# A two-layer graph attention kernel: the first layer's shift taken from 512 rows, its first chunk mixed in f32 beside the preparation, and the second layer's tables built chunk by chunk inside the first layer

## The chip, the core and the metric

The kernel runs on one core of a Trainium2 chip. The metric is the device time of one execution in microseconds (us). Of three runs of the kernel before, the median is 755.94 us (754.74 to 757.03).

## What is computed

Two graph attention layers over 4096 nodes with 128 features, each with a layer norm, a relu and a residual.

```python
def layer0(hidden, adj, W, b):              # hidden = relu(layernorm(x))
    e = einsum('knd,md->knm', hidden * W[k], hidden) + b[k]
    e = leaky_relu(e, 0.2)
    alpha = where(adj == k + 1, e[k], -9e15)        # k = 0..3
    return softmax(alpha, -1) @ hidden
def layer1(input, adj, W, a):               # input = relu(layernorm(x))
    h = input @ W
    e = (h @ a1)[:, None] + (h @ a2)[None, :]
    e = where(e > 0, e, 0.2 * e)
    e = where(adj > 0, e, -9e15)
    return elu(softmax(e, 1) @ h)
x = x + layer0(relu(layernorm(x)), adj, W0, b0)
x = x + layer1(relu(layernorm(x)), adj, W1, a)
```

The drawn adj holds only 0 and 1 and is sparse (at most 122 neighbours of 4096).

## The kernel before

The 4096 rows are 32 tiles of 128. A chunk is 512 output rows (C = 8 chunks), and within a chunk the 4096 source rows are taken in K = 16 pairs of two tiles. Each engine has its own instruction stream, written out by hand, with semaphores between them, so the order in each stream is the order in the code.

**Preparation.** x arrives in four loads. VectorE takes mean and variance (norm_stats), ScalarE the root (make_std), VectorE the reciprocal (norm). Per group g of four tiles ScalarE makes h (make_h, L627, "hold<-xs"), TensorE transposes it (turn_h), ScalarE keeps the high half in f16 and squares it (keep_turned, L633 and L635), TensorE sums the squares (sum_rho), and VectorE keeps the low half and the maximum (low_turned, max_rho). From the largest rho of all rows set_shift bounds every logit; this shift goes into the exponentials. Only then come the logits, since logits(0) waits for all eight maxima.

**Layer one.** For each pair p, `logits(p)` makes 512 x 256 logits in f16 high and low parts (three matmuls a tile, L435 to L437) and adds the mask with four small matmuls (L439). ScalarE `exps(p)` takes two exponentials of 1024 columns (steep and gentle, L650 and L651), VectorE `larger(p)` the larger (L886), `high(p)` casts it to f16 (L891) and `lower(p)` takes the rest (L895). `mix(p)` follows three pairs behind (LAG = 3) with 24 f16 matmuls (L465 to L468). Every fourth pair (is_whole) isn't split but mixed in f32 with 8 matmuls (L463, recorded as 16). At pair 15 one bf16 matmul each adds the small base from `thirds` (L472). mask blocks of two pairs are converted from int32, one half by ScalarE (L643) and one by POOL (L392), out of a ring of three adj loads, and stored to DRAM for layer two. During chunk 0 VectorE also splits h (split_h) and TensorE sums h (sum_h, 64 matmuls).

**Closing a chunk.** `close(c, step)`, six steps in the pairs 4 to 9 of the next chunk, divides, adds x, takes the statistics and makes u = relu(x - mean); TensorE transposes u (turn_u) and projects it on W1 with a1 and a2 (project), ScalarE keeps the result for all 32 tiles in hWx (keep_hW). rstd is multiplied in later.

**The seam.** After chunk 7: its closing, the root of all variances (with two loads of ScalarE's function table), its transposes and projection; then t and s for all rows, their maxima spread with matmuls, the exponentials k_col, the row s through DRAM into all partitions.

**Layer two.** For pair (c, q) ScalarE makes two relus of s + t (L731), VectorE two comparisons with the transposed mask ("sides", over L1029 and under L1030, a ring of eight), and TensorE sums each side with a table of 2 x 129 columns (high and low half of k_col times h): 16 matmuls of 258 columns a pair (L538 and L540), each output tile j in a bank of its own. The tables are made in chunk 0: fill (L1010), table_high on ScalarE (L722), table_low (L1016), two pairs ahead of their use. `scale_u` and `add_v` join the two sums at pair 5 of the next chunk, `close1` ends a chunk. The flag, a sum of checks (the bounds on shift, norm of W1, denominators), decides at the end whether a slow general branch is run.

Of the kernel before, what the change touches and what calls it, by code (L numbers as in the profile page):

```python
# [6 lines left out]
ALU = mybir.AluOpType  # L7
# [17 lines left out]
SPAN0 = 13.0  # L25
TOP1 = 11 * math.log(2.0)
SPAN1 = 9.0
NORM1 = 900.0
# [9 lines left out]
JOIN_G, HIGH_G, LOW_G = 5, 8, 10  # L38
CLOSE = 4
TURN_U, KEEP_U, PROJECT, KEEP_HW = 9, 13, 13, 1  # L40
SUM_H = 12
WHOLE = 4
ROUND = 2
TOTALS_AT = 3
KEEP_TOTALS = 11


def two_layer_graph_attention(nc, x, adj, w0, b0, w1, a1, out):
# [15 lines left out]
    with ExitStack() as ctx:  # L64
# [15 lines left out]
        hold = sb("hold", [P, T * (HF + HC // 2)], F32)  # L80
        hs = hold[:, 0:T * HF].rearrange("p (t c) -> p t c", c=HF)
        hcat = hold[:, T * HF:T * (HF + HC // 2)].bitcast(F16).rearrange("p (t c) -> p t c", c=HC)
# [10 lines left out]
        u_part = sb("u_part", [P, CB, HT], F32)  # L93
        num = sb("num", [P, CB, TC], F32)
        u = sb("u", [P, CB, D], F32)
        uT = sb("uT", [P, CW], F32)
        hWx = sb("hWx", [P, T, HX], F32)
        tables = hold[:, 0:T * HT].bitcast(F16).rearrange("p (s t c) -> p s t c", s=2, c=HT)
# [4 lines left out]
        ones_h = sb("ones_h", [P, P], F16)  # L103
# [18 lines left out]
        std = sb("std", [P, T], F32)  # L122
        rstd = sb("rstd", [P, T], F32)
        nmr = sb("nmr", [P, T], F32)
        eps = sb("eps", [P, 1], F32)
        unused = sb("unused", [P, 1], F32)
        most = sb("most", [P, GROUPS + 4], F32)
        shift = sb("shift", [P, 12], F32)
        oks = sb("oks", [P, T + 3], F32)
        ok_sum = sb("ok_sum", [P, 1], F32)  # L130
        den = sb("den", [P, CB], F32)
        rden = sb("rden", [P, CB], F32)
        s_col = sb("s_col", [P, T], F32)
        t_col = sb("t_col", [P, T], F32)
        k_col = [sb(f"k_col{i}", [P, T], F32) for i in range(2)]
        y_col = sb("y_col", [P, T], F32)
        share = [sb(f"share{i}", [P, T], F32) for i in range(2)]
        s_rows = sb("s_rows", [T, P], F32)
        flag = sb("flag", [1, 1], I32)

        squares = [flat(prob, BF16)[:, r * CW:(r + 1) * CW] for r in range(2)]
        turned_mask = flat(adj_in, BF16).rearrange("p (r m n) -> p r m n", r=ADJ_RING, n=CW)
        s_b = flat(hT, F32)
# [3 lines left out]
        full = flat(gentle)[:, 0:3 * CB * TC].rearrange("p (r b c) -> p r b c", r=3, b=CB)  # L147
        w_sum = flat(prob)[:, 0:CB * HT].rearrange("p (b c) -> p b c", c=HT)
        agg = h_chunk[:, :].rearrange("p (b c) -> p b c", c=D)
        diag_s = flat(gentle)[:, 0:CW]  # L150
        diag_t = flat(gentle)[:, CW:CW + 2 * P]
# [11 lines left out]
        def mixed_to(c, j):  # L163
            return accs[c % 2][:, (j // 2) * CW + (j % 2) * TC:(j // 2) * CW + (j % 2 + 1) * TC]
# [105 lines left out]
        def is_whole(p):  # L270
            return p % WHOLE == WHOLE - 1
# [968 lines left out]
```

## Time and profile before

| what | value |
|---|---|
| median of 3 runs | 755.94 us (754.74 to 757.03) |
| profiled execution, its own time | 756.18 us |
| its span | 754.5 us |
| mean granted TensorE clock | 0.98 |
| TensorE matmul busy | 692.8 us, 92% |
| VectorE busy | 653.5 us, 87% |
| ScalarE busy | 585.8 us, 78% |
| POOL busy | 124.0 us, 16% |
| DMA | 141.88 MB, mean 188 GB/s |

Busy time is the union of an engine's instructions; matmuls overlap in the records, so the mean duration of one (0.22 us for 128 columns) is longer than the step from one to the next (0.06 us). An arrow, as in "[9.04 <-DVE split L1030]", says how long the engine was idle and what ended that. DVE is VectorE, ACT ScalarE, PE TensorE, PEld its weight loads, and a clock of 1.00 is 2.4 GHz.

### The profile page before, as it was taken

The numbers are of one execution on the slowest core, as the hardware profiler recorded it, in microseconds if no ns is written. First come the engines' busy times: TensorE is split into PE (matmuls) and PEld (weight loads), VectorE is DVE, ScalarE is ACT, GpSimd is POOL, SyncE is SP. The second block draws the span as 40 slices with busy tenths as digits, with TensorE's granted clock in tenths as the row PEclk, the third lists the DMA queues.
The fourth block names the chain that finished last, engine by engine and source line by source line (L and its number), as shares of the span: only waits on it lengthen the run. The fifth ranks groups of instructions, "written<-read, shape, count | busy, mean of one in ns | idle before, by whom it ended". The sixth has DMA issues, their size and how long they took to land.

```text
span 754.5 us, 17078 instructions
## 1 busy us (share of the span) xinstructions
PE 692.8 (92%) x6961; PEld 558.3 (74%) x6961; DVE 653.5 (87%) x1047; ACT 585.8 (78%) x750; POOL 124.0 (16%) x90
## 2 busy tenths in 40 slices
PE   0678999999999999999999999639999999999995
PEld 0246787787787787777877777527888888888884
DVE  5689989989989979989989898679998898898893
ACT  3976878888888888888888888557896797797771
POOL 1121313421322312323213220000000000000000
PEclk9999999999999999999999999959999999999998
DMA  8195757767777767767777765425576766866810
GB/s 251 52 312 187 236 183 237 236 226 230 252 234 232 239 220 251 249 214 248 234 231 252 233 216 120 106 98 113 113 181 136 184 153 145 184 148 147 182 40 17
DMA packets 205858, 141.88 MB, mean 188 GB/s; under 512 B 135088, under 2 KB 172240, under 8 KB 205648
## 3 DMA queue, kind: packets, MB, share of 16 engines
q1 hardware_dynamic: 205136, 138.64, 62.9%
q0 software_dynamic: 640, 2.10, 0.8%
q8 instruction: 57, 0.93, 0.5%
q14 instruction: 25, 0.20, 0.1%
HBM read 71.50 MB, written 35.67 MB: 142 GB/s over the span
## 4 chain that ended last, share of the span: by engine, by line
PE 82%; DVE 9%; ACT 4%; issue 3%; DMA 1%; SPq 0%; POOLq 0%; POOL 0%; DVEq 0%; ACTq 0%
PE zp L538 13%; PE accs L540 13%; PE accs L463 8%; PE zp L439 7%; PE zp L435 7%; PE zp L436 7%; PE zp L437 7%; PE accs L466 6%; PE accs L465 6%; PE accs L468 5%; ACT hold L627 2%; DVE split L1030 1%; DVE mask L1029 1%; PE accs L493 1%; DVE split L895 1%
## 5 line engine op out<-in xcount | busy, mean ns | idle before, releaser
L538 PE MATMUL zp<-hold,mask 128*128 128x258 f16 x1024 | 228.1, 275 | 11.5 <-DVE split L1030 10.2
L540 PE MATMUL accs<-hold,split 128*128 128x258 f16 x1024 | 228.0, 274 | 0.0
L650 ACT ACTIVATE steep<-zp,shift,scale 128x1024 f32<-128x1024 f32 x128 | 154.0, 1203 | 72.5 <-PE zp L439 71.0
L392 POOL TENSOR_SCALAR mask<-adj_in 128x1024 bf16<-128x1024 int32 x64 | 115.3, 1802 | 333.2 <-PE zp L439 172.0
L731 ACT ACTIVATE steep<-hT,t_col 128x512 bf16<-128x512 f32 x256 | 160.8, 710 | 4.7 <-DVE split L1030 4.7
L651 ACT ACTIVATE gentle<-zp,shift,slope 128x1024 f32<-128x1024 f32 x128 | 153.2, 1197 | 0.0
L886 DVE TENSOR_TENSOR prob<-steep,gentle 128x1024 f32<-128x1024 f32 x96 | 117.9, 1228 | 34.6 <-ACT gentle L651 32.9
L465 PE MATMUL accs<-hold,split 128*128 128x129 f16 x768 | 137.7, 220 | 5.9 <-DVE split L895 5.8
L466 PE MATMUL accs<-hold,split 128*128 128x128 f16 x768 | 137.9, 223 | 0.0
L468 PE MATMUL accs<-hold,split 128*128 128x129 f16 x768 | 137.5, 219 | 0.0
L439 PEld LDWEIGHTS zp<-far,mask 128*128 128x128 bf16 x1024 | 79.3, 98 | 61.5 <-issue 1.9
L538 PEld LDWEIGHTS zp<-hold,mask 128*128 128x128 bf16 x1024 | 99.5, 97 | 28.2 <-issue 10.6
L895 DVE TENSOR_TENSOR split<-prob,split 128x1024 f16<-128x1024 f32 x96 | 118.5, 1235 | 0.0
L540 PEld LDWEIGHTS accs<-hold,split 128*128 128x128 bf16 x1024 | 100.1, 98 | 13.6
L1029 DVE TENSOR_TENSOR mask<-steep,adj_in 128x1024 bf16<-128x1024 bf16 x128 | 87.8, 686 | 19.5 <-PE accs L540 17.8
L435 PE MATMUL zp<-gT_hi,hT 128*128 128x512 f16 x256 | 97.9, 382 | 3.3 <-ACT mask L643 2.0
L439 PE MATMUL zp<-far,mask 128*128 128x128 bf16 x1024 | 99.6, 220 | 0.0
L436 PE MATMUL zp<-gT_lo,hT 128*128 128x512 f16 x256 | 97.9, 382 | 0.0
L437 PE MATMUL zp<-gT_hi,hT 128*128 128x512 f16 x256 | 97.8, 382 | 0.0
L891 DVE CAST split<-prob 128x1024 f16<-128x1024 f32 x96 | 94.9, 989 | 1.1
L1030 DVE TENSOR_TENSOR split<-steep,adj_in 128x1024 bf16<-128x1024 bf16 x128 | 87.6, 684 | 0.0
L465 PEld LDWEIGHTS accs<-hold,split 128*128 128x128 f16 x768 | 74.0, 96 | 7.8 <-DVE split L895 7.8
(149 smaller groups left out, 801.0 us busy)
## 6 DMA issues: line engine op xcount, KB each, us to landing
adj_in<-in_adj_dram SPq DMA_DIRECT2D x64, 1024.0 KB, 6.5
mask_kept<-mask SPq DMA_DIRECT2D x64, 512.0 KB, 3.2
xs<-in_x_dram SPq DMA_DIRECT2D x4, 512.0 KB, 7.8
out_dram<-u POOLq DMA_DIRECT2D x8, 256.0 KB, 3.3
hT<-s_kept SPq DMA_DIRECT2D x1, 1792.0 KB, 6.3
adj_in<-mask_kept SPq DMA_TRANSPOSE x32, 6.4
w0all<-in_L_gnn_W_dram SPq DMA_DIRECT2D x1, 256.0 KB, 4.3
a1b<-in_L_gnn_a_dram SPq DMA_DIRECT2D x1, 128.0 KB, 6.9
```

Of the source, the lines that this page charges most:

```text
L435: nc.tensor.matmul(dst, hT_hi[:, cols(t)], g_hi, start=True, stop=False, skip_group_check=True)
L436: nc.tensor.matmul(dst, hT_hi[:, cols(t)], g_lo, start=False, stop=False, skip_group_check=True)
L437: nc.tensor.matmul(dst, hT_lo[:, cols(t)], g_hi, start=False, stop=False, skip_group_check=True)
L439: mm = nc.tensor.matmul(dst[:, cols(j)], mask[:, b % MASK_RING, j, cols(t % CB)], far[:, :], start=False, stop=(j == CB - 1), skip_group_c ...
L465: nc.tensor.matmul(dst, split[:, 0, r, blk], hcat[:, t, 0:TC], start=first, stop=False, skip_group_check=True)
L466: nc.tensor.matmul(dst[:, 0:D], split[:, 0, r, blk], hcat[:, t, TC:TC + D], start=False, stop=False, skip_group_check=True)
L468: mm = nc.tensor.matmul(dst, split[:, 1, r, blk], hcat[:, t, 0:TC], start=False, stop=False, skip_group_check=True)
L538: nc.tensor.matmul(U[j][:, 0:HT], over[:, r, blk], tables[:, 0, t, :], start=(t == 0), stop=(t == T - 1), skip_group_check=True)
L540: mm = nc.tensor.matmul(V[j][:, 0:HT], under[:, r, blk], tables[:, 1, t, :], start=(t == 0), stop=(t == T - 1), skip_group_check=True)
L650: nc.scalar.activation(steep[:, r, :], zp[r][:, :], ACT.Exp, bias=shift[:, 8:9], scale=scale0[:, 0:1])
L651: nc.scalar.activation(gentle[:, r, :], zp[r][:, :], ACT.Exp, bias=shift[:, 9:10], scale=slope0[:, :]).then_inc(exped, 1)
L731: ins = nc.scalar.activation(relu[:, n % RELU_RING, i * CW:(i + 1) * CW], s_b[:, cols(c, CW)], ACT.Relu, bias=t_col[:, t:t + 1])
```

## The change

- **Shift.** Only the first 512 rows are squared and summed. Their largest rho times GUESS0 = 1.15 stands for that of all rows. set_shift is four small steps behind one maximum; new checks (check_lowest, and a floor of 2^-4 for each denominator that isn't empty) guard it.
- **Preparation.** x comes in eight loads, the first ahead of everything, w0T second, adj block 0 behind the second of them. rstd is made by POOL as (var + eps)^-0.5; ScalarE makes no root of variances, so it loads the exponential's table once at the start. Groups 1 to 7 are made inside chunk 0: turn_h(p//2+2) on TensorE, keep_turned and make_h on ScalarE, low_turned and norm_stats on VectorE behind odd pairs.
- **Chunk 0.** All 16 pairs are mixed in f32 (is_whole for p < K), with h in f32 held in hs_temp (which shares its memory with the tables) and hs_keep. VectorE takes the even mask halves of chunk 0. h is split for the later chunks in pairs 8 to 15. The sums of h come from ScalarE's accumulator (h_part) and one matmul.
- **Tables inside layer one.** rstd is multiplied into u before the projection. hWx holds one chunk. In chunk c (2 to 7) VectorE keeps s and t of chunk c-2 (pair 2), ScalarE makes its exponentials (pair 9), VectorE fills (10, 11), ScalarE takes the high halves (12, 13), VectorE the low halves (14, 15). The top of t is that of chunk 0's rows alone (through DRAM). Chunks 6 and 7 are closed, projected and put into the tables inside chunk 0 of layer two. The close starts at pair 3 and has five steps; g's low half goes from pair 10 to 12.
- **SP's queue.** s is stored per chunk element by element (512 floats), and loaded in slices of 512 columns for each chunk of layer two; the first three transposed masks are loaded behind the last stores.
- **Layer two, chunk 0.** Its sums are packed, 129 columns at a time into the two banks of zp[0] and zp[1] (mix1_first): 32 matmuls of 129 columns a pair. Chunk 1 opens with all its U sums (in accs), then its V sums (mix1_opening).

```diff
 def is_whole(p):
-    return p % WHOLE == WHOLE - 1
+    return p < K or p % WHOLE == WHOLE - 1
...
# SP
-    for g in range(ADJ_RING):
-        load_maskT(g)
-    sp.wait_ge(s_rows_kept, 1)
...
+    if c >= 2 and q == STORE_S:
+        store_s(c - 2)
+        if c == 2:
+            sp.dma_start(t_kept.rearrange("t p -> p t"), st[:, slots(0), 1],
+                         allow_slow_non_contiguous=True).then_inc(t_stored, 16)
+    if c == 2 and q == STORE_S + 2:
+        sp.wait_ge(t_stored, 16)
...
+    def store_s(c):
+        sp.wait_ge(st_made, c + 1)
+        sp.dma_start(s_kept[slots(c), :].rearrange("t p -> p t"), st[:, slots(c), 0],
+                     allow_slow_non_contiguous=True).then_inc(s_stored, 16)
...
# POOL
+    def make_rstd(n):
+        pool.wait_ge(stats_made, n + 1)
+        nc.gpsimd.tensor_scalar(vare[:, tiles], mv[:, tiles, 1], EPS, None, ALU.add).then_inc(own, 1)
+        pool.wait_ge(own, n + 1)
+        nc.gpsimd.tensor_tensor(of[:, tiles], vare[:, tiles], minus_half[:, :], ALU.pow).then_inc(rstd_made, 1)
+        pool.wait_ge(rstd_made, n + 1)
+    for p in range(5, PAIRS, 2):
+        if c == 0 and k in (5, 7, 9, 11):
+            make_rstd(4 + (k - 5) // 2)
         convert(p)
+        if c and k == 11:
+            make_rstd(GROUPS + c - 1)
...
# TensorE
-    for g in range(GROUPS):
-        turn_h(g)
-        if g:
-            sum_rho(g - 1)
-    sum_rho(GROUPS - 1)
+    turn_h(0)
+    sum_rho()
     for p in range(PAIRS + LAG):
         logits(p); mix(p - LAG)
+        if p == 0:
+            turn_h(1)
+        if p % 2 and p // 2 + 2 < GROUPS:
+            turn_h(p // 2 + 2)
+        if p == EARLY_SUMS:
+            early_sums()
...
+    def mix1_first(c, q):
+        for k in range(q, q + ROUND):
+            for i in range(2):
+                for j in range(CB):
+                    for to, sides, of in ((zp[0], over, 0), (zp[1], under, 1)):
+                        nc.tensor.matmul(packed(to, j), sides, tables[:, of, t, 0:TC], ...)
+                        mm = nc.tensor.matmul(packed(to, j), sides, tables[:, of, t, TC:HT], ...)
+        mm.then_inc(mixed1, CB)
...
+    if c == 0:
+        pe.wait_ge(table_lo, 2 * (q // 2 + 1))
+        mix1_first(c, q)
+        if q == LAST_TURN_U:   turn_u(C - 1)      # 4
+        if q == LAST_PROJECT:  project(C - 1)     # 6
+        if q == LATE_SUMS:     late_sums()        # 12
...
# ScalarE, chunk 0 of layer two
+    if q == 1:   keep_hW(C - 2); scale_rows(C - 2)
+    if q == 3:   table_high(C - 2, 0); table_high(C - 2, 1)
+    if q == 7:   keep_uT(C - 1)
+    if q == 9:   keep_hW(C - 1); scale_rows(C - 1)
+    if q == 11:  table_high(C - 1, 0); table_high(C - 1, 1)
...
# VectorE, chunk 0 of layer two, behind sides(0, q)
+    if q == 1:   keep_st(C - 2); fill(C - 2, 0); fill(C - 2, 1)
+    if q == 3:   close(C - 1, 0..3)
+    if q == 4:   table_low(C - 2, 0); table_low(C - 2, 1)
+    if q == 5:   close(C - 1, 4)
+    if q == 9:   total_h1()
+    if q == 11:  keep_st(C - 1); fill(C - 1, 0); fill(C - 1, 1)
+    if q == 13:  table_low(C - 1, 0); table_low(C - 1, 1)
+    if q == 14:  later()
```

## Rows read from the trace of the kernel before

**Rows 1.** The slices of the page, 40 of 18.9 us each: TensorE, and GB/s.

```profile
PE   0678999999999999999999999639999999999995
...
GB/s 251 52 312 187 236 183 237 236 226 230 252 234 232 239 220 251 249 214 248 234 231 252 233 216 120 106 98 113 113 181 136 184 153 145 184 148 147 182 40 17
```

**Rows 2.** Table by stage: window, length, busy us of each engine, clock, DMA share, GB/s.

```profile
0.00:39.40 39.40, 13.32 (x40) 6.57 (x40) 23.84 (x97) 26.61 (x60) 5.60 (x21) 1.00 0.46 145
...
157.00:211.00 54.00, 53.99 (x601) 42.37 (x599) 49.77 (x65) 45.95 (x47) 13.60 (x8) 1.00 0.73 236
...
486.00:503.00 17.00, 6.36 (x17) 3.67 (x17) 10.47 (x43) 7.14 (x18) 0.00 (x0) 0.67 0.23 90
...
507.00:511.00 4.00, 3.68 (x18) 2.62 (x19) 4.00 (x8) 3.30 (x6) 0.00 (x0) 0.50 0.00 0
```

**Rows 3.** Chain of waits in order of time: start us, us, engine and line.

```profile
36.17 0.57 ACT prob L635
...
39.44 0.58 PE zp L435
...
66.54 1.84 PE accs L463 x16
...
69.90 0.22 PE zp L439 x4
...
112.38 0.50 PE accs L463 x4
...
166.07 0.50 PE accs L463 x4
```

**Rows 4.** Timeline of VectorE, layer two's first chunk: start us, us, line, operation.

```profile
503.35 0.69 DVE L1029 TENSOR_TENSOR mask<-steep,adj_in 128x1024 bf16<-128x1024 bf16 x1 [0.33 <-ACT steep L731]
...
504.56 1.30 DVE L1016 TENSOR_TENSOR hold<-gentle,hold 128x516 f16<-128x516 f32 x2
```

**Rows 5.** Timeline at the seam and after, TensorE and VectorE.

```profile
484.43 0.22 PE L472 MATMUL accs<-thirds,picks 128*128 128x129 bf16 x1
...
487.35 0.38 DVE L920 BATCH_NORM_AGGREGATE mv<-stat 128x2 f32<-128x6 f32 x4
...
507.32 0.37 PE L538 MATMUL zp<-hold,mask 128*128 128x258 f16 x1 [9.04 <-DVE split L1030]
...
548.08 0.27 PE L538 MATMUL zp<-hold,mask 128*128 128x258 f16 x1 [1.29 <-DVE prob L1035]
...
745.29 0.27 PE L540 MATMUL accs<-hold,split 128*128 128x258 f16 x1
```

**Rows 6.** Timeline, preparation on ScalarE and the sums of h on TensorE.

```profile
14.72 1.65 ACT L627 ACTIVATE hold<-xs,nmr,rstd 128x128 f32<-128x128 f32 x4 [2.13 <-DVE nmr L815]
...
98.80 0.22 PE L478 MATMUL accs<-hold,ones_h 128*128 128x129 f16 x1
...
102.51 0.22 PE L480 MATMUL accs<-hold,ones_h 128*128 128x128 f16 x1
```

**Rows 7.** DMA issues of the page: tile, times, KB, us from issue to landing.

```profile
adj_in<-in_adj_dram SPq DMA_DIRECT2D x64, 1024.0 KB, 6.5
...
w0T<-in_L_gnn_W_dram SPq DMA_DIRECT2D x1, 2.0 KB, 5.8
```

**Rows 8.** Groups by line from 211.2 to 264.9, VectorE and ScalarE.

```profile
L886 DVE TENSOR_TENSOR prob<-steep,gentle 128x1024 f32<-128x1024 f32 x12 | 14.7, 1222 | 4.1 <-ACT gentle L651 3.9
...
L650 ACT ACTIVATE steep<-zp,shift,scale 128x1024 f32<-128x1024 f32 x17 | 20.5, 1203 | 8.6 <-PE zp L439 8.5
```

**Rows 9.** Waits from 211 to 479: who for whom, us, times, longest.

```profile
PEld accs L465 <- DVE split L895: 0.7, 4, 0.2
```

**Rows 10.** Timeline in a steady chunk, VectorE and POOL.

```profile
241.92 1.46 POOL L392 TENSOR_SCALAR mask<-adj_in 128x1024 bf16<-128x1024 int32 x1 [3.75 <-DMA adj_in<-in_adj_dram]
...
242.51 1.42 DVE L891 CAST split<-prob 128x1024 f16<-128x1024 f32 x1
...
268.24 0.69 DVE L891 CAST split<-prob 128x1024 f16<-128x1024 f32 x1
```

More of the change, by code:

```diff
@@ L218, in two_layer_graph_attention @@
         gen_row = flat(adj_in)[:, 0:N]
-        gen_prob = hold[:, 0:N]
-        gen_t = flat(hWx)[:, 0:N]
+        gen_prob = flat(tables, F32)[:, 0:N]
+        gen_t = flat(mask, F32)
         gen_far, gen_sum = steep[:, 0, :], steep[:, 1, :]
@@ new lines, in set_top, with fill @@
+            def set_top():
+                dve.wait_ge(t_landed, 16)
+                link(nc.vector.tensor_reduce(top[:, :], s_b[:, 1, :], AX.X, ALU.max))
+                link(nc.vector.tensor_scalar(shift[:, 2:3], top[:, :], -1.0, TOP1, ALU.mult, ALU.add))
+                nc.vector.tensor_scalar(shift[:, 3:4], top[:, :], -SLOPE, TOP1, ALU.mult, ALU.add).then_inc(top_made, 1)
+            def fill(c, i):
+                dve.wait_ge(e_made, c + 1)
+                wait(dve, table_lo, 2 * (c - 1) + i + 1)
+                nc.vector.tensor_tensor(full[:, i, :, :], hWx[:, :, 2:D + 3],
+                                        k_col[i][:, slots(c)].unsqueeze(2).to_broadcast([P, CB, TC]), ALU.mult).then_inc(table_full, 1)
@@ new lines, in table_low @@
+            def table_low(c, i):
+                dve.wait_ge(table_hi, 2 * c + i + 1)
+                nc.vector.tensor_tensor(tables[:, i, slots(c), TC:HT], full[:, i, :, :], tables[:, i, slots(c), 0:TC],
+                                        ALU.subtract).then_inc(table_lo, 1)
+            dve.wait_ge(consts_set, 5)
+            norm_stats(0)
+            prepare_w0()
+            norm(0)
+            norm_stats(1)
+            convert(0)
+            norm(1)
+            norm_stats(2)
+            low_turned(0)
@@ L949, in _ @@
             low_g(0)
-            max_rho(GROUPS - 1)
             set_shift()
-            split_h(0)
+            norm(2)
+            norm_stats(3)
+            convert(2)
+            norm(3)
             for p in range(PAIRS + 1):
@@ L956, in _ @@
                     larger(p)
-                if p and not is_whole(p - 1):
+                if p > K and not is_whole(p - 1):
                     lower(p - 1)
@@ L972, in _ @@
                     low_g(c + 1)
-                if 1 <= c < C and CLOSE <= k < CLOSE + 6:
-                    close(c - 1, k - CLOSE)
-            for step in range(6):
-                close(C - 1, step)
-            dve.wait_ge(std1_made, 1)
-            nc.vector.reciprocal(rstd[:, :], std[:, :]).then_inc(rstd1_made, 1)
-            dve.wait_ge(rstd1_made, 1)
-            dve.wait_ge(hW_kept, T)
-            nc.vector.tensor_tensor(t_col[:, :], hWx[:, :, 1], rstd[:, :], ALU.mult).then_inc(st_made, 1)
@@ L1071, in later @@
-                nc.vector.tensor_scalar(share[1][:, :], s_col[:, :], shift[:, 0:1], 0.0, ALU.add, ALU.max).then_inc(y_made, 1)
-                nc.vector.memset(base[1][:, D:TC], N * TINY).then_inc(later_made, 1)
-                dve.wait_ge(later_made, 2)
-                nc.vector.tensor_reduce(ok_sum[:, :], oks[:, :], AX.X, ALU.add).then_inc(oks_made, 1)
-            fill(0)
-            fill(1)
-            table_low(0)
-            table_low(1)
-            later()
+                dve.wait_ge(st_made, C)
```

886 lines of the change are left out of this document (515 added, 371 removed).

## The prediction

> **What bounds the kernel now.** I read the slices of the page first [rows 1]: TensorE is at 9 tenths nearly everywhere except in the first three slices and around slices 26 and 27. So the span has two holes, and the rest belongs to TensorE. The table by stage [rows 2] sizes them: TensorE is busy 13.32 of the first 39.40 us, 53.99 of 54 in steady chunks of layer one, 6.36 of 17 between the layers. The chain of waits [rows 3] says who owns the first hole: it runs along ScalarE (four scaled rows, the copy, the square, eight times, the last square at 36.17), because the shift needs the largest rho of all rows; the first logits come at 39.44. Chunk 0 ends with the last mix of the chain's row at 112.38, at 112.9, so it costs 73.5 us where a steady chunk's period is 53.7 (112.38 to 166.07 [rows 3]). In layer two's first chunk VectorE, which also fills the tables between the sides, is late [rows 4]. Layer one's last matmul ends at 484.65, layer two's first begins at 507.32, its second chunk at 548.08 [rows 5]: 63.4 us, where each later chunk takes 28.2 ((745.40 - 548.08) / 7, so 0.110 for each of its 256 matmuls of 258 columns). These three places are what the change works on.
>
> **Stage A, start to the end of chunk 0.** Removed: eight rounds of preparation ahead of the first logits, seven of eight rho sums and maxima, 64 h sums (98.80 to 102.57, 3.8 us of TensorE, 0.059 each [rows 6]), and VectorE's 12 casts and 12 subtractions of chunk 0. Added on TensorE: 12 pairs are mixed in f32, 1.84 us a pair [rows 3] where a split pair takes 24 x 0.059 = 1.4 [rows 6], so 12 x 0.43 = +5.2 us.
> The first logits: x of 512 rows is 256 KB and lands no later than w0T, which took 5.8 us for its 2 KB (a block's 1 MB takes 6.5); w0T, issued second and not fourth, lands near 7.1 [rows 7]. VectorE then has ten steps, one long, eight or nine small at 0.2 (2.5 us), and the norm: 10.0. ScalarE: table of exponentials until 11.0, four rows 1.65 [rows 6], TensorE's four transposes 1.1, copy 0.6, g 0.7: 15.0; VectorE subtracts twice (0.7 each): 16.4, so the first logits start there and not at 39.4. adj block 0 must have landed: 1.75 MB up to its end, 7 us at the first slice's 251 GB/s [rows 1], so it is no later. rstd by a power on POOL isn't in the trace; a small step of POOL or VectorE takes 0.2, and I take two, with 0.1 and 1.0 each for ends; it lies ahead of w0's landing, which is why neither end moves the sum. The shift (square, one matmul, a maximum, four small steps) is ready at 18.
> The ramp is ScalarE's: two exponentials 2.3 us a pair (1.20 each, overlapping by 0.1 [rows 8]), and per two pairs a copy 0.6 and four rows 1.65, so 3.45 a pair. Walking it (logits of pair 0 done 19.8 at half clock, exponentials of pairs 0 to 5 done at 22.1, 26.8, 31.4, 33.7, 38.4, 40.7) TensorE catches up at pair 8, whose logits end at 49.1. From there TensorE owns it: 11 mixes x 1.84 + 10 logits x 1.74 (68.38 to 70.12 [rows 3]) + transposes, sums and thirds 1.7 = 39.3, so 88.4. Behind an idle stretch the granted clock was 0.50, the 1.2 GHz level, for the first 3.7 busy us of layer two [rows 2]; for such a piece in the ramp I add 1.5: 90.0. Against 112.9 that is **-23**, bounds -19 and -26. VectorE has per two pairs 2.3 (maxima) + 0.7 + 1.2 (stats) + 1.1 (convert; DVE's conversion from int32 isn't in this trace; ScalarE's is 1.05 and POOL's 1.04 at best; 0.6 and 2.4 for ends) + 1.1 (h split, late) = 6.4 of TensorE's 7.6, so it hides; were a convert 2.4 it would be 7.7, a loss of 0.1 a pair of pairs.
>
> **Stage B, chunks 1 to 7.** TensorE does the same work. VectorE gets, for six chunks (2 to 7), two fills and two table subtractions (0.60 a step [rows 4]) and a small copy, 2.5 us, less three small copies 0.4 and no reciprocal step: +2.1 a chunk. Its idle time in a steady chunk is 4.3 us, before the maxima, waiting for ScalarE [rows 8]. So it goes to about 96 percent, and on average it fits. Locally it is close already: four times between 211 and 479 a weight load waits up to 0.2 us for a low half [rows 9]. The change takes g_low from pair 10 to 12 and puts the first fill in its place, so pair 10 gains a little; pairs 12 to 14 get 1.8 us more ahead of them. I take 0.3 us a chunk, **+2** in all. Bounds: 0, and +9 where all 24 steps take 0.73 longer, which is what a cast gets beside a POOL conversion (1.42 at 242.51, POOL at 241.92, against 0.69 alone, as at 268.24 [rows 10]): 17.5 us of VectorE's time, less the 13 that stay idle, plus the local stalls, doubled. ScalarE gets two copies of 0.64 and two short exponentials, less two copies of h W: +1 of 8.6 idle [rows 8], nothing. The POOL engine's rstd waits for the statistics in the middle of its conversions; the conversion behind it is due seven pairs ahead and ScalarE's half of the block comes as late, so the cover is some 10 us; gone, it would cost up to 3 a chunk (not in my sum).
> The Trainium skill, page "SBUF — State Buffer", section "Who interferes with whom", speaks against this part: a VectorE instruction with two inputs in SBUF contends with a POOL instruction that reads SBUF, and the new fills and table subtractions are of this kind. By it the upper bound would be the value of stage B and the sum 721; the rows show it for the cast only.
>
> **Stage C, the seam and layer two's first chunk.** The closing of chunk 7, its std, two table loads, transposes, projection, maxima, two spreads over TensorE and the store of s all leave TensorE's path: 484.65 to 507.32 was idle but for 6.4 us, and the first 3.7 us after it ran at 1.2 GHz [rows 2, 5]. What is late next is VectorE. The first sums, packed, take 512 matmuls of 129 columns; h's at 98.80 to 102.51 went at 0.059 [rows 6]: 30 us, +1.5 against 28.2; with chunk 7's transposes, projection and sums (0.44, 0.95, 0.5) it is 31.5, so TensorE alone would reach 516. VectorE's walk, from 480.8 (its last subtraction): table low 481.4, sides at 1.2 a pair, fills and lows 1.2 for two [rows 4], the closing 2.8 (484.65 to 487.73 less three copies [rows 5]) plus u 0.87: sides of pair 3 at 487.5, of pair 5 at 494, of pair 9 at 499.7. TensorE mixes pairs 0 to 3 until 492.0, waits 2 for pair 5, turns u, mixes until 502, projects (502.9). Now ScalarE's copy of h W sits in its queue ahead of the relus of pair 10, so VectorE waits for these until 505.5; fills and table copies hold up the relus of pair 12 in the same way until 511.8. Sides of pair 13 come at 514.2, the table's lows 515.4, the checks (ten small steps, 2.2) 518.8, pair 15 at 520. TensorE ends the chunk at 523.6. In the next chunk scale_u comes only after six more relus: its V sums wait from 525.4 until 528, some 3.5 in all. So 42.5 where it was 63.4: **-21**, bounds -31 (TensorE alone) and -14 (each hand-off half as long again).
> New waits on TensorE's queue (the flag, the base, u_scaled) hold its later mixes too; SP's s stores and loads stand ahead of mask transposes that are due 14 us later. Stage D: seven chunks and the close are as they were, 548.08 to the end.
>
> **Sum.** 754.5 - 23 + 2 - 21 = 712.5 of span; around the span the profiled run has 756.18 - 754.5 = 1.7, so 714.2 for its own time. That run stands 0.2 above the median of 755.94: 714.0.
>
> **Rivals.** (1) VectorE becomes the bound of chunks 2 to 7: +2.1 a chunk, and each fill and table step at double length beside POOL. For: 49.4 of 53.7 us are busy already. Against: 4.3 us idle, and POOL converts for 14 of 54 us only [rows 2]. Each of six chunks 1.5 longer: 723. (2) Stage C costs nothing beyond TensorE's time, because the ring of four relus and the eight sides cover ScalarE's detours: 31.5 for 42.5, 703. (3) Slower: the element-wise stores of s and t. Seven times in layer one SP stores 512 single floats, once it waits for their landing, and adjacency loads and mask stores queue behind. w0T, 512 such floats too, landed in 5.8 us; a block load is issued six pairs (20 us) before its use and lands in 6.5 [rows 7], a lead of 13.6. From 13.6 us a store on, TensorE waits; to eat 42 us, seven stores must take 20 us each: then 757 or more. Nothing in the trace is near that. The Trainium skill ("DMA: Bandwidth & Descriptors", "Specifications") asks for 512 bytes or more for the line rate; the row of w0T, four bytes each, already holds what that costs. (4) The change doesn't do what it says: a check trips and the general branch runs. Its VectorE passes over 1024 columns, 16 of three steps of some 1.2 for each of 32 row blocks, are 1,800 us already. Computed from the drawn inputs, the guess is 1.15 x 27.65 = 31.8 against a largest rho of 30.9, and the bounds hold (13.4 against 26, 2.41 against 3.125, the lowest t 7.56 under the top against 9, no non-empty denominator under 15).
>
> **How the numbers follow.** Forecast (all steps within their bounds, 706 to 722) 0.62; rival 1 0.17; rival 2 or better 0.13; a partial gain between 735 and 753 0.03; within 0.3 percent (753.7 to 758.2; a measurement here can't tell less from no change) 0.01; slower, rivals 3 (0.03) and 4 (0.01), 0.04. The stages' bounds added to 755.9 are 699 (-26, 0, -31) and 732 (-19, +9, -14); all bad or all good together is unlikely, so 701 to 730. Faster 0.95, same 0.01, slower 0.04.
>
> **What would show it.** In the trace after: first logits at 16 to 18; chunk 0's last thirds at about 90; chunk periods of 53.7 to 54.1, with VectorE busy 51.5 of them; no stall of the conversions on adj over 6 us; layer two's first matmul directly behind layer one's last; 42.5 us from there to the second chunk with VectorE waiting for relus at pairs 10 and 12, full clock throughout; the last stage 206.4 long. Wrong: the first logits after 25 (a landing or the POOL chain of rstd is later), a period over 55, or the half clock in the seam.

## The result and the profile after

| | before | after |
|---|---|---|
| median of 8 runs | 755.63 us (754.74 to 757.03) | 748.48 us (745.30 to 751.95) |
| ratio | | 0.9905, 95% interval 0.9886 to 0.9924 |
| profiled execution, its own time | 756.18 us | 749.21 us |
| its span | 754.5 us | 747.4 us |
| mean granted TensorE clock | 0.98 | 0.99 |

The forecast was 714.0 us with a range of 701 to 730. The kernel became faster, by 7 us (0.95%) where 42 were forecast. The stages say where the 35 us are. I take the ends of the chunks from the last matmul on `thirds` of each. In the timeline of TensorE of the changed kernel, for chunks 0, 1, 2, 3 and 7:

```profile
90.12 0.22 PE L569 MATMUL accs<-thirds,picks 128*128 128x129 bf16 x1
...
143.99 0.22 PE L569 MATMUL accs<-thirds,picks 128*128 128x129 bf16 x1
...
210.90 0.22 PE L569 MATMUL accs<-thirds,picks 128*128 128x129 bf16 x1
...
269.62 0.22 PE L569 MATMUL accs<-thirds,picks 128*128 128x129 bf16 x1
...
496.09 0.22 PE L569 MATMUL accs<-thirds,picks 128*128 128x129 bf16 x1
```

The second chunk of layer two opens here, and its V sums wait twice (2.09 and 0.21):

```profile
537.90 1.96 PE L635 MATMUL accs<-tables,mask 128*128 128x258 f16 x16 [0.54 <-DVE split L1199]
...
541.95 1.13 PE L649 MATMUL zp<-tables,split 128*128 128x258 f16 x8 [2.09 <-ACT full L869]
...
543.29 1.14 PE L649 MATMUL zp<-tables,split 128*128 128x258 f16 x8 [0.21 <-DVE prob L1205]
```

| stage | before | forecast | after |
|---|---|---|---|
| A, start to the end of chunk 0 | 112.9 | 90.0 | 90.3 |
| B, chunks 1 to 7 | 371.7 | 373.7 | 406.0 |
| C, to layer two's second chunk | 63.4 | 42.5 | 43.9 |
| D, the rest | 206.4 | 206.4 | 207.2 |

(Before: [rows 3, 5]. C after: 537.90 - 496.3, and 2.3 for the two stalls.) Nearly all of the error, 32 of 35 us, lies in chunks 1 to 7. They took 53.9, 66.9, 58.7, 58.2, 58.0, 58.7 and 51.6 us, where before they took 53.7 and the last 49.6. The slices of the page after, TensorE and GB/s, which answer to [rows 1]:

```profile
PE   0899999959998998999998999989599999999995
...
GB/s 235 253 242 330 198 235 254 171 24 354 232 105 300 257 123 277 268 160 232 259 180 201 290 171 163 257 11 139 84 201 179 177 152 174 179 156 167 180 37 17
```

Once in each chunk from chunk 2 on the bytes drop: 24, 105, 123, 160, 180, 163, and 11 between the layers (least clearly in chunk 6, at 180). Before, layer one never fell under 183. What SP issues at the drop of chunk 3 (start us, us):

```profile
204.90 0.46 SPq L331 DMA_DIRECT2D adj_in<-in_adj_dram  x1
215.18 0.36 SPq L354 DMA_DIRECT2D s_kept<-st  x1
215.63 0.46 SPq L338 DMA_DIRECT2D mask_kept<-mask  x1
216.18 0.46 SPq L331 DMA_DIRECT2D adj_in<-in_adj_dram  x1
219.29 0.38 SPq L338 DMA_DIRECT2D mask_kept<-mask  x1
219.76 7.50 SPq L331 DMA_DIRECT2D adj_in<-in_adj_dram  x1
```

SP, the engine that issues these transfers, stands for 10 us waiting for s of the chunk (`st_made`), then issues the store of s (2 KB, 512 single floats) and right behind it a mask store and an adjacency load. The load after the next mask store takes 7.50 us only to be issued. The DMA view of 211 to 232, in 40 slices of 0.53 us (busy tenths, GB/s, and median us from issue to landing):

```profile
DMA  0000000002499900009297325734976998999999
GB/s 20 0 0 0 0 0 0 0 0 2 88 347 287 23 0 0 0 0 16 6 27 10 2 2 21 23 12 33 150 90 199 308 277 285 355 384 386 392 392 417
...
adj_in<-in_adj_dram SPq DMA_DIRECT2D x3, 1024.0 KB, 15.2
mask_kept<-mask SPq DMA_DIRECT2D x3, 512.0 KB, 9.7
```

From 217.8 to 225.2 the queues move under 30 GB/s, from 220.5 on with 2 to 9 tenths of the engines busy: packets are under way and hardly end. I call this the freeze. The same view of the kernel before, 211 to 232, has

```profile
adj_in<-in_adj_dram SPq DMA_DIRECT2D x3, 1024.0 KB, 6.4
mask_kept<-mask SPq DMA_DIRECT2D x3, 512.0 KB, 3.1
```

And who pays, by the waits from 211 to 270, and by ScalarE's timeline there:

```profile
ACT steep L772 <- remote: 5.8, 1, 5.8
```

```profile
220.25 1.21 ACT L773 ACTIVATE gentle<-zp,shift,slope 128x1024 f32<-128x1024 f32 x1
227.25 1.20 ACT L772 ACTIVATE steep<-zp,shift,scale 128x1024 f32<-128x1024 f32 x1 [5.79 <-remote]
```

ScalarE stops for 5.8 us in front of an exponential whose logits had been finished at 222.05. The profile names no engine and no transfer of this core as what released it ("remote"). It does so once in each of chunks 2 to 7: 38.6 us in six times (12.2 in chunk 2, 4.6 to 5.8 in the others), which the kernel before has not once. In chunk 2 TensorE stops as well:

```profile
169.55 0.27 PE L562 MATMUL accs<-hcat,split 128*128 128x129 f16 x1 [7.75 <-issue]
```

Behind that stop its granted clock is 0.50 (the 1.2 GHz level) from 169 to 172 and 1.00 from 173 on. In chunks 3 to 7 it stays at 1.00.

### The profile page after: what moved, and what is told of

Read it like the earlier page. It is cut to its first block, busy times and chain, and to the rows that moved or that the text cites. A ratio compares the mean times of both kernels' runs of the same rounds, so it can differ in the third digit from the quotient of the medians.

```text
span 747.4 us, 17164 instructions
## 1 busy us (share of the span) xinstructions
PE 679.5 (91%) x6985; PEld 551.8 (74%) x6985; DVE 632.6 (85%) x990; ACT 568.2 (76%) x738; POOL 163.5 (22%) x126
## 4 chain that ended last, share of the span: by engine, by line
PE 57%; issue 16%; DVE 11%; ACT 11%; another core or an unknown queue 4%; DMA 1%; SPq 0%; POOLq 0%; POOL 0%; DVEq 0%; ACTq 0%
PE zp L662 10%; PE accs L660 10%; PE accs L559 7%; ACT gentle L773 5%; PE zp L534 4%; PE zp L530 4%; PE zp L532 4%; PE zp L531 4%; DVE split L1063 3%; DVE prob L1052 3%; PE accs L562 2%; PE accs L563 2%; PE accs L565 2%; ACT steep L772 2%
## 5 line engine op out<-in xcount | busy, mean ns | idle before, releaser
L772 ACT ACTIVATE steep<-zp,shift,scale 128x1024 f32<-128x1024 f32 x128 | 154.2, 1205 | 93.3 <-PE zp L534 54.7
L662 PE MATMUL zp<-tables,split 128*128 128x258 f16 x784 | 173.0, 272 | 0.0
L660 PE MATMUL accs<-tables,mask 128*128 128x258 f16 x784 | 173.0, 273 | 0.0
L860 ACT ACTIVATE steep<-s_b,st 128x512 bf16<-128x512 f32 x256 | 160.5, 711 | 3.3 <-DVE split L1199 3.2
L562 PE MATMUL accs<-hcat,split 128*128 128x129 f16 x672 | 120.4, 220 | 17.9 <-DVE split L1063 10.2
L565 PE MATMUL accs<-hcat,split 128*128 128x129 f16 x672 | 120.1, 218 | 2.2 <-issue 2.2
L563 PE MATMUL accs<-hcat,split 128*128 128x128 f16 x672 | 120.4, 222 | 0.0
L1063 DVE TENSOR_TENSOR split<-prob,split 128x1024 f16<-128x1024 f32 x84 | 106.3, 1265 | 0.0
L1057 DVE CAST split<-prob 128x1024 f16<-128x1024 f32 x84 | 76.8, 915 | 14.2 <-PE accs L565 9.7
L660 PEld LDWEIGHTS accs<-tables,mask 128*128 128x128 bf16 x784 | 75.8, 97 | 10.7
L662 PEld LDWEIGHTS zp<-tables,split 128*128 128x128 bf16 x784 | 76.2, 97 | 10.0
L562 PEld LDWEIGHTS accs<-hcat,split 128*128 128x128 f16 x672 | 64.5, 96 | 17.0 <-DVE split L1063 13.6
```

The costliest lines, as they stand in the source:

```text
L562: nc.tensor.matmul(dst, split[:, 0, r, blk], hcat[:, t, 0:TC], start=first, stop=False, skip_group_check=True)
L563: nc.tensor.matmul(dst[:, 0:D], split[:, 0, r, blk], hcat[:, t, TC:TC + D], start=False, stop=False, skip_group_check=True)
L565: mm = nc.tensor.matmul(dst, split[:, 1, r, blk], hcat[:, t, 0:TC], start=False, stop=False, skip_group_check=True)
L660: nc.tensor.matmul(U[j][:, 0:HT], over[:, r, blk], tables[:, 0, t, :], start=False, stop=(t == T - 1), skip_group_check=True)
L662: mm = nc.tensor.matmul(V[j][:, 0:HT], under[:, under_slot(c * K + k), blk], tables[:, 1, t, :], start=False, stop=(t == T - 1), skip_grou ...
L772: nc.scalar.activation(steep[:, r, :], zp[r][:, :], ACT.Exp, bias=shift[:, 8:9], scale=scale0[:, 0:1])
```

## The experiments

Chunk ends are read as above; "periods" are the times from one to the next. Each total is the median of its runs; the ratio to the kernel before has its 95% interval.

**1. The stores as runs of 16 bytes.** `st` is laid out so that the four values of a partition are neighbours, and DRAM takes them as they stand:

```diff
-st = sb("st", [P, T, 2], F32)
+st = sb("st", [P, 2, T], F32)
-sp.dma_start(s_kept[slots(c), :].rearrange("t p -> p t"), st[:, slots(c), 0], ...)
+sp.dma_start(s_kept[c, :, :], st[:, 0, slots(c)])
 # relus: s_b read with a stride of 4 elements
```

> The changed kernel, but s and t of a chunk are stored as 128 runs of 16 bytes (one per partition) in place of 512 single floats, loaded in that order, and the relus read s with a step of four. Nothing else is changed and all is computed. In the changed kernel chunk 0 ended at 90.2 as forecast, and chunks 1 to 7 took 406.1 us where the kernel before took 371.7. Theory 1 (the element-wise store holds up the DMA queues, and TensorE runs out of masks or instructions behind it): the gaps of GB/s go, the chunks take 372 to 378, the time is 714 to 720. Theory 2 (VectorE, ScalarE or POOL have too much to do in a chunk): the chunks stay near 58 us each and the time at 745 or above. Theory 3 (it is the number of descriptors that costs, so a quarter of it is left): 722 to 728.

Measured: 790.57 us, 1.0451 (1.0419 to 1.0484). That is slower, which none of the three theories had expected, and still it answers the question, because the two layers part. Layer one: chunk 7 ends at 466.2 for 496.3, with periods of 54.4 to 55.1; the drops in GB/s are gone. Layer two pays for the stride. The group of the relu by line and form, of this kernel from 466 to 700 and of the changed kernel from 496 to 740 (busy us, mean ns):

```profile
L858 ACT ACTIVATE steep<-s_b,st 128x512 bf16<-128x512 f32 x190 | 214.7, 1296 | 0.0
```

```profile
L860 ACT ACTIVATE steep<-s_b,st 128x512 bf16<-128x512 f32 x249 | 156.2, 711 | 3.3 <-DVE split L1199 3.2
```

A relu of 128x512 f32 read with a stride of 16 bytes takes 1296 ns, read in order 711. The busy time of one is 1.13 us (214.7 / 190), of a pair's two 2.3, more than TensorE's 1.76 for a pair (16 x 0.110, [rows 5]), so ScalarE is the one that bounds layer two.

**2. The store alone, in the kernel before.** Three forms of a store of the same 512 floats (from `ident`, to a place that nobody reads), one in each of chunks 2 to 7, without a wait:

```diff
+if b // (K // 2) >= 2 and b % (K // 2) == 3:
+    sp.dma_start(spare[b // (K // 2), :, :].rearrange("t p -> p t"), ident[:, 0:CB], ...)
     store_mask(b)
```

One puts the floats side by side ("packed"), one gives each 64 bytes of its own (`[C, CB, P, 16]`, element 0; "padded"), one stores 128 runs of 16 bytes.

> The kernel before, with one thing added: in chunks 2 to 7, ahead of the mask store of block 3, SP stores 512 constant floats element by element to a DRAM tensor that nobody reads. No engine waits for it. Theory 1: each store costs the chunk 4 to 5 us as in the changed kernel, and the time is 755.6 + 6 x 4.5 = 783 (775 to 790). Theory 2: within 2 us of 755.6, since no engine has more to do.

> As the kernel before with the added element-wise stores, but each of the 512 floats goes to a 64-byte line of its own in DRAM. If the cost is in many small writes to the same lines, it is gone: within 3 us of 755.6. If it is in the number of 4-byte elements alone, it is as with the packed ones, some 783.

> As the kernel before with the added stores, but of 128 runs of 16 bytes, packed. If the number of pieces decides, a quarter of the packed elements' cost, some 7 us; if the pieces that share a line decide (4 and not 16), likewise a quarter or less: 756 to 763. If any small store of this kind freezes the queues, as much as the elements: 783.

Measured: packed 758.91 us, 1.0043 (1.0027 to 1.0059); padded 755.23, 1.0001 (0.9991 to 1.0011); runs 754.90, 0.9995 (0.9985 to 1.0005). Periods are 54.3 to 54.8 with the packed one, 53.7 with both others. The same 512 descriptors of 4 bytes, padded, cost nothing, so it isn't their number or size. The packed one came out between its two expectations (783 and 755.6 with 2 us either way). The DMA views, 21 us from just ahead of chunk 3's store, packed and then padded:

```profile
GB/s 103 392 349 166 230 285 296 402 410 303 56 8 0 0 222 306 80 2 8 39 18 21 20 27 66 140 220 234 179 316 359 343 371 347 367 390 414 414 406 404
...
adj_in<-in_adj_dram SPq DMA_DIRECT2D x4, 1024.0 KB, 8.5
mask_kept<-mask SPq DMA_DIRECT2D x3, 512.0 KB, 6.5
```

```profile
GB/s 66 388 369 172 207 312 335 390 406 306 34 16 0 0 185 382 328 236 257 277 273 390 414 250 35 0 0 14 371 376 240 236 296 257 374 410 332 66 23 47
...
adj_in<-in_adj_dram SPq DMA_DIRECT2D x4, 1024.0 KB, 6.5
mask_kept<-mask SPq DMA_DIRECT2D x3, 512.0 KB, 3.1
spare<-ident SPq DMA_DIRECT2D x1, 2.0 KB, 6.4
```

The packed store makes the freeze (5 us at 2 to 80 GB/s), and one freeze costs 3.9 us in six chunks by the medians. In the profiled execution, the slowest of the four at 761.8 us, it is 0.6 to 1.1 us a chunk. That the lead which I had counted hides the rest is my reading of it. The Trainium skill ("DMA: Bandwidth & Descriptors", "Specifications") says that a transfer under 512 bytes is done as a read-modify-write. All three forms are under 512 bytes, and only one of them freezes, so that limit doesn't tell them apart; and no run here shows the read-modify-write itself.

**3. Two stores back to back**, packed, and then with the floats 32 bytes apart (two in 64 bytes in place of sixteen):

```diff
+    sp.dma_start(spare[...].rearrange("t p -> p t"), ident[:, 0:CB], ...)
+    sp.dma_start(spare2[...].rearrange("t p -> p t"), ident[:, 0:CB], ...)
```

> The kernel before with two packed single-float stores back to back in each of chunks 2 to 7, where d1_elements had one (+1.0 us a chunk). If a block's lead hides most of one freeze and a second one runs past it: chunk periods of 59 to 65, total +30 to +60 us. If the cost is plain and linear: periods of 55.7, total +7 to +8 us.

> d4_two with its single floats 32 bytes apart, two to a 64-byte line in place of sixteen. If any two writers of one line are enough for the freeze: as d4_two, 787 us, periods near 60. If the freeze grows with the writers to a line: periods below 54.5, total 755 to 759.

Measured: packed 787.35 us, 1.0423 (1.0394 to 1.0452), periods 61.7, 55.3, 58.4, 59.8, 61.8, 55.1 in chunks 2 to 7; 32 bytes apart 754.83, 0.9992 (0.9982 to 1.0003), all 53.7. So what matters is how close together the single writes lie: at every 4 bytes they freeze the queues, at every 16 (the runs), 32 or 64 they do nothing. Which unit they collide in, 64 bytes or a larger piece of DRAM, no run tells. Two packed stores cost 28 us more than one (32.3 for 3.9), far from linear, as it would be if the second ran past the lead. In the DMA view of 21 us from 221 adjacency loads land after a median of 18.1 us:

```profile
GB/s 0 215 378 300 191 234 328 324 398 417 169 37 12 0 0 281 127 29 14 84 57 23 12 18 14 27 10 2 31 47 27 64 109 90 135 164 179 226 335 304
...
adj_in<-in_adj_dram SPq DMA_DIRECT2D x3, 1024.0 KB, 18.1
```

**4. Runs of 16 bytes, and the order undone by POOL.** As experiment 1, and POOL copies each loaded slice of s into its order, once a chunk:

```diff
+nc.gpsimd.tensor_copy(s_b[:, c % 2, :].rearrange("p (b q) -> p b q", b=CB),
+                      s_raw[:, c % 2, :].rearrange("p (q b) -> p b q", b=CB))
```

> The changed kernel with s and t stored as 128 runs of 16 bytes a chunk, as in e1_runs, and POOL putting the loaded slice of s back in order (one copy a chunk, contiguous for ScalarE). Theory A (the packed single-float stores cost the 34 us of layer one): chunk ends as in e1_runs, periods 54.4 to 55.1, chunk 7 ending near 466; relus at 711 ns again; total 748.5 - 28.7 = 720, perhaps 716 to 722. Theory B (the loss in layer one is given back later, or e1_runs' layer one was only moved by its slower second layer): 740 or more.

Measured: 717.78 us, 0.9505 (0.9489 to 0.9521). The relu is back at 713 ns. Chunk 7 ends at 468.7, periods 54.4 to 55.1. Theory A holds: the packed stores cost 30.7 of 748.5 us. Of the spans (747.4 and 715.5) 27.6 lie ahead of chunk 7's end and 4.3 behind it, where the stores of chunks 6 and 7 are issued and ScalarE stops for 5.5 us more ("remote"), which this kernel doesn't. POOL's copies aren't quite free: chunk 7 takes 50.8 us here, and in all kernels that have them, for 49.6 in experiments 1, 5 and 6, and POOL's first two copies lie in it (4.20 us from 441.56; TensorE waits 1.07 for a low half at 449.66). That they cause it was not tested. The DMA view of 198 to 219, where the same three transfers stand in the same order behind the same wait of SP:

```profile
GB/s 31 12 16 0 0 0 0 0 0 0 4 246 332 293 187 183 269 324 359 367 390 382 396 394 406 423 394 402 179 82 287 330 296 219 250 281 359 390 402 222
...
adj_in<-in_adj_dram SPq DMA_DIRECT2D x3, 1024.0 KB, 7.3
mask_kept<-mask SPq DMA_DIRECT2D x3, 512.0 KB, 3.9
s_kept<-st SPq DMA_DIRECT2D x1, 2.0 KB, 1.4
```

**5. The changed kernel, without SP's wait.** The stores of s, still packed, one block later in SP's queue (`STORE_S` 4 for 3). They go out at the same point of a chunk, 4.1 us behind its start, but the mask store and the load that had stood behind them now stand ahead.

> The changed kernel with the stores of s one pair later in SP's queue, so that SP doesn't wait for the table of s; the stores are the same. Theory A1 (a freeze of the queues and SP's wait add up past the lead of an adjacency block): chunks 3 to 7 near 55 in place of 58.3, total 15 to 17 us less, about 732. Theory A2 (the freeze alone is longer than the lead here, since it holds back instructions too): chunks 3 to 7 at 58, total 745 to 750.

Measured: 726.51 us, 0.9617 (0.9592 to 0.9643); periods 60.4 in chunk 2 and 54.8 to 55.1 in chunks 3 to 6. The periods are A1's; the total is 22.0 less where A1 had 15 to 17, since chunk 2 fell too. So of the 58.7 us of a chunk, 3.7 are neither the freeze nor the wait but both together: a wait of 10 us with another form of store costs nothing (experiment 4), and the freeze without the wait (loads of 10.4 us in this kernel's chunk 3) costs nothing more in chunks 3 to 6 either.

**6. Is the wait enough, and which transfer carries it?** First the packed store of experiment 2 with a wait of SP ahead of it (`sp.wait_ge(exped, 2 * (b - 3) + 4)`), in the kernel before. Then the changed kernel with one of the two transfers put ahead of wait and store:

```diff
 if c >= 2 and q == STORE_S:
+    load_adj(b + ADJ_RING)        # the other: store_mask(b)
     store_s(c - 2)
-    store_mask(b); load_adj(b + ADJ_RING)
+    store_mask(b)                 # the other: load_adj(b + ADJ_RING)
```

> d1_elements with one more thing: SP waits for the exponentials of a chunk's pair 3 before it issues its 512 single floats, so that the block's mask store and adjacency load are issued behind them, some 10 us later than without. d1_elements cost 1.0 us a chunk. If the changed kernel's loss in chunks 3 to 7 (58.3 for 53.7) is this wait and the packed store together: periods of 57 to 59 here, total 755 + 20 to 30. If something else of the changed kernel is needed for it: periods of 54.5 to 55.5, total 760 to 766.

> The changed kernel with the adjacency load of that block issued ahead of the wait and the store of s, its mask store still behind. If the late adjacency block carries the loss: chunks 3 to 7 at 55, total near e6_store_later's 726.5. If the late mask store carries it: chunks 3 to 7 stay at 58, total near 748.

> The changed kernel with the mask store of that block issued ahead of the wait and the store of s, its adjacency load still behind. If the late adjacency block carries the loss: chunks 3 to 7 stay at 58, total near 748. If the late mask store carries it: 55 and 727.

Measured: with the wait 777.57 us, 1.0295 (1.0265 to 1.0325), periods 56.8 to 57.9. Wait and packed store are enough. ScalarE's stop comes with them (waits from 90 to 500):

```profile
ACT steep L658 <- remote: 26.3, 6, 5.0
```

Adjacency first: 722.97, 0.9572 (0.9544 to 0.9600), chunks 3 to 6 at 54.6 to 54.7. Mask store first: 733.40, 0.9710 (0.9612 to 0.9808), 54.6 to 55.8. I had expected one of them to stay at 58; neither does. With only the adjacency load behind the store a little of the loss is left (0.5 a chunk), with only the mask store none: in chunks 3 to 6 the full loss needs both. In chunk 2 it is another matter: 66.1 with the adjacency load behind the stores, 61.1 with the mask store behind them, 66.9 in the changed kernel, so there the late load carries it. (The second kernel was run twice, 730.34 and 736.46, so its total says less than its periods.)

What exactly holds ScalarE for 5 us, no run shows. An engine that waits for a late block is named so elsewhere (POOL, by `adj_in`), and this one isn't. One rival is untested: that instructions come late behind the same freeze. The page of the changed kernel lists a DMA queue named so, 57 packets of 16 KB:

```profile
q8 instruction: 57, 0.93, 0.5%
```

Read in windows of half a microsecond, these packets come 17.5 us apart or more at five of the six freezes of the changed kernel and 16.0 apart at the sixth (chunk 5), and at most 14.5 apart otherwise in layer one. In experiment 4's kernel they are at most 14.0 apart, but the kernel before has one gap of 16.0 too. And TensorE stops inside the logits of a pair, between matmuls that have no wait between them in the kernel. It goes on just ahead of ScalarE (227.25) in chunk 3, and in chunks 4 to 6 in the same way:

```profile
227.15 0.34 PE L534 MATMUL zp<-far,mask 128*128 128x128 bf16 x3 [0.17 <-issue]
```

That points to the instructions and doesn't show it: in five of the six chunks the late packet is recorded 0.3 to 3.6 us behind ScalarE's restart and not ahead of it. It stays open.

**7. What is left in layer one.** Without the freeze a chunk takes 54.6 to 55.1, not 53.7. The kernel of experiment 9 (below) was run with the fills of chunks 1 to 5 cut to one column a tile (half of VectorE's added steps in chunks 3 to 7; that part of layer two's tables is left out), and with both fills behind pair 11 in place of 10 and 11:

> e9_order with the fills of the tables of chunks 1 to 5 left out but for one column a tile (two of VectorE's four added steps of 0.6 us in each of chunks 3 to 7; the second layer's output is wrong by that). If the 0.9 to 1.4 us a chunk over 53.7 is VectorE's added work: chunks 3 to 7 shorter by 0.5 to 1.0 each, total 3 to 5 us under e9_order's 713.6. If it comes from the other moved steps or SP's waits: periods stay at 54.6 or more, total within 1 us.

> e9_order with both fills of the tables behind pair 11 of a chunk (a pair that isn't split, where VectorE has 0.9 us to spare) in place of behind pairs 10 and 11. TensorE waits 0.6 to 1.1 us a chunk for a low half there, at two places. If that is local lateness: periods of chunks 3 to 7 fall from 55.1 by 0.3 to 0.6, total 2 to 4 us under e9_order. If VectorE's total work is the bound: no change.

Measured: cut, 710.31 us (709.95 to 710.86) for 713.61, periods 54.1 for 54.6 to 55.1; moved, 711.94 (711.23 to 712.80), 1.7 less where 2 to 4 were expected, two of the periods of 55.1 become 54.6. So half of VectorE's added steps are worth 0.5 to 1.0 of the 0.9 to 1.4 us, and their place a part. That the other half makes the remaining 0.4 is likely and was not tested. Windows of chunk 3 (length; busy of TensorE, weight loads, VectorE, ScalarE, POOL; clock, DMA share, GB/s), experiment 4's kernel and the cut one:

```profile
198.50:253.10 54.60, 53.99 (x593) 42.09 (x592) 52.32 (x65) 47.22 (x51) 20.83 (x10) 1.00 0.72 233
```

```profile
198.70:252.80 54.10, 53.85 (x594) 42.09 (x592) 51.41 (x66) 47.09 (x50) 16.19 (x10) 1.00 0.72 235
```

**8. The start.** Experiment 7's moved kernel, with rows 0 to 511 scaled before w0 and the bias have landed:

```diff
-prepare_w0(); norm(0)                     # VectorE
+norm(0); prepare_w0()
-(root of w0, table of exponentials); make_h(0)   # ScalarE
+make_h(0); (root of w0, table of exponentials)
```

> e12_fills with rows 0 to 511 scaled before w0 and the bias have landed (norm(0) ahead of prepare_w0 on VectorE, make_h(0) ahead of the root of w0 on ScalarE), so that only g waits for them; in the changed kernel the first row was made at 13.25 us and the first logits came at 18.99, behind the bias that landed at 9.9. By my walk of stage A every us that the first logits gain is gained at the end of chunk 0, since ScalarE's ramp and then TensorE go on without a stop: the first logits 3 to 4 us earlier, near 15, chunk 0's end at 86, total 3 to 4 us under e12_fills. Rival: the adjacency's first blocks (landing at 12 to 20 us) or POOL's roots then bound the ramp, and under 1.5 us is left at chunk 0's end.

Measured: 710.49 us, 0.9411 (0.9395 to 0.9426). First logits 16.07 for 18.10, chunk 0's end 87.1 for 89.5, the span 3.0 less, the median 1.5. What the start gains (2.0), chunk 0's end gains whole (2.4; the other kernels' ends lie between 88.9 and 90.3). The start gained only 2.0 of the 3 to 4 expected. The first logits wait for g's low half:

```profile
16.07 0.59 PE L542 MATMUL zp<-gT_hi,hT 128*128 128x512 f16 x1 [1.57 <-DVE gT_lo L983]
```

It isn't the weights that hold it (VectorE has scaled them by 10.0) but the order in VectorE's stream. The high half is ready at 13.2, and VectorE first converts a mask half (12.57, behind an adjacency landing) and takes the statistics of the next rows (13.45 and 14.36), and comes to g's low half at 15.22.

**9. The order in layer two's first chunk.** Experiment 4's kernel, with ScalarE's detours for chunk 7 two pairs later and VectorE's one later. ScalarE's waits for s and t are opened to match: relus of pairs 12 and 13 need seven chunks of them, where they needed all eight:

```diff
-q == 7: keep_uT(C-1)   q == 9: keep_hW, scale_rows   q == 11: table_high x2
+q == 9: keep_uT(C-1)   q == 11: keep_hW, scale_rows  q == 13: table_high x2
-q == 11: keep_st, fills   q == 13: table_low x2
+q == 12: keep_st, fills   q == 14: table_low x2
```

> e8_runs_pool with another order in layer two's first chunk: ScalarE keeps h W of chunk 7 and scales it at pair 11 in place of 9 and makes the high halves at 13 in place of 11; VectorE keeps t and s and fills at 12, low halves and checks at 14; waits on the table of s opened one chunk at a time. If relus held up by ScalarE's detours are what layer two's first chunk waits for (as I predicted, with stalls for pairs 10 and 12), it is 2 to 6 us less than e8_runs_pool. If VectorE's total work is what it waits for, the same within 1 us; if the later tables come too late for pairs 14 and 15, up to 3 us more.

Measured: 713.61 us, 0.9445 (0.9430 to 0.9461), 4.2 less than experiment 4. From chunk 7's end to the second chunk's first matmul it is 34.6 us for 38.3. VectorE's wait for relus in that stretch, changed kernel, experiment 4 and this one:

```profile
DVE mask L1198 <- ACT steep L860: 11.9, 4, 4.5
```

```profile
DVE mask L1210 <- ACT steep L872: 7.6, 4, 2.9
```

```profile
DVE mask L1210 <- ACT steep L872: 4.1, 4, 2.6
```

## Why the prediction was wrong, by its own steps

**Stage A, right.** 90.3 for 90.0, with two misses that cancel. First logits came at 18.99, not 16.4, because I took the weights as landed with w0T (7.1), and VectorE waits for all three loads; the bias, 2 KB behind them, landed last, at 9.9:

```profile
bias<-in_L_gnn_b_dram SPq DMA_DIRECT2D x1, 2.0 KB, 7.5
...
w0T<-in_L_gnn_W_dram SPq DMA_DIRECT2D x1, 2.0 KB, 2.8
```

The ramp made it good. The exponentials of pair 5 ended at 42.2 (forecast 40.7), so 2.6 of lateness at the start were 1.5 there, and TensorE was full from 30 on, where I had let it catch up at pair 8 (49.1). The window of 30 to 50:

```profile
30.00:50.00 20.00, 19.93 (x169) 15.98 (x168) 17.49 (x44) 19.78 (x32) 8.61 (x9) 1.00 0.63 211
```

VectorE's int32 conversion, which I had bounded by 0.6 and 2.4, takes 0.68 a half (5.4 us in eight). POOL's power takes 1.04, just over the end of 1.0 that I had given it. Experiment 8 shows that the walk's rule holds: the start's time goes through to the end of chunk 0.

**Stage B, wrong: +34.3 for +2.** Two terms are in it. The one I had, VectorE's added steps, is at most 0.9 to 1.4 a chunk, not 0.3 (experiment 7 bears out half of it): experiment 4's kernel needs 379.1 us for chunks 1 to 7, +7.4, inside my bounds of 0 and +9, and I should have taken a value nearer the upper one, as TensorE waits for low halves near the added steps (0.19 at 229.41 and 0.42 at 243.49 in chunk 3 of that kernel). The reason that I gave for the upper bound didn't come: beside POOL the added steps took no longer. In experiment 4's kernel fills of 0.69 us start at 284.97 and 287.85, while it is POOL that needs 8.72 us (from 283.30) for two conversions, which take 1.2 to 1.7 each elsewhere in that chunk. The one I had at nothing, the store of s, is the rest, 27 us. The step that failed is this price of nothing in the sum, and it rests on rival 3: "From 13.6 us a store on, TensorE waits ... seven stores must take 20 us each ... Nothing in the trace is near that", with w0T's row as the price of a store. That row is a load: 512 reads of 4 bytes that landed in 5.8 us. The trace of before has no packed write of single floats at all (its s goes out in rows of 128 floats), so the price was unknown, and no bound could come from this row. And the lead of 13.6 us was not free: the sum left out that SP waits 10 us for the table of s ahead of the store, a wait that I had named only for t ("once it waits for their landing"). Alone the freeze costs 0.6 to 1.1 us a chunk (experiment 2), alone the wait nothing (experiment 4); together they make 3.7 (experiments 5 and 6). Why they make more together than apart stays open. Chunk 2 with its two stores, s and t, lost 13 us; it looks like experiment 3's two stores, and the wait for t's landing was not tested apart. Rival 3 was the right rival. It had a threshold in it, and a chance of 0.03; its end of 757 needed 42 us eaten where 31 were.

**Stage C, right in size (43.9 for 42.5), by two errors.** 4.3 us of it are the freeze again (39.6 without it, experiment 4, counted in the same way). The rest was over my 31.5 for TensorE alone by 8 and not by 11 (a slip beside it: 63.4 - 31.5 is 31.9, so the bound of -31 should have been -32). The cause was as predicted: relus late behind ScalarE's detours. After, VectorE waits for them at 511.76, 516.93, 522.66 and 535.29, and experiment 9 takes 3.7 us away by moving these detours (and the wait that goes with them).

**Stage D, right:** 207.2 for 206.4. **Rival 1** (VectorE bound) has its grain of truth in experiment 7, at 1 us a chunk in place of 1.5. **Rival 2** didn't come, but experiment 9 (36.0, with 1.4 of stalls) went nearly half of the way from 39.6 to its 31.5. **The sum** for the kernel that the change meant to be, 714.0, is nearly what experiment 4 reaches (717.8), and experiment 9 with another order (713.6); it wasn't what the change was.

## What to carry to other kernels

Price a DMA by a row of the same direction and shape; a load of single elements says nothing of a store of them, and where the trace has none, the range must reach to the case that it stops the queues. Count what stands ahead of a transfer in its queue (here SP's wait of 10 us) against the lead of those behind it, in the same sum as its own cost. Values that lie side by side in DRAM should go out as runs and not one by one, and the order is put right on the chip: here that alone gave 717.78 us for 748.48. With the orders of experiments 7 to 9 it is 710.49, 5.9% under the kernel before.

## What was not expected of the hardware

- 512 floats stored side by side as single elements hold the core's transfers for some 5 to 7 us: adjacency loads of 1 MB land in 8.5 to 15.2 us (medians of a view) for 6.5 [rows 7]. 32 bytes apart, 64 bytes apart, or as runs of 16 bytes they cost nothing (754.83, 755.23 and 754.90 us for 758.91).
- Two of them back to back cost 32.3 us in six chunks where one costs 3.9.
- Where SP's wait comes ahead of them, ScalarE stops for something that the profile doesn't name, 4.6 to 5.8 us a chunk and 12.2 in chunk 2; once TensorE stops within a mix for 7.75 us (161.8 in the chain, "issue"). The packets of the instruction queue come up to 26 us apart there, for at most 14.5 elsewhere in layer one.
- ScalarE reads 512 f32 with a stride of 16 bytes at 1296 ns for 711.
